# State space stage: side projections cut into three parts, delta moved to the logarithms, the gate's copy one place later

**Trace summary.** One profiled execution on the slowest core, in us unless ns is written; L12 is line 12 of the kernel. 1 busy time (PEld: TensorE's weight loads), 2 busy tenths in 40 slices (PEclk: granted clock), 3 DMA queues, 4 the chain that ended last, 5 costly groups with the idle time before them and its releaser, 6 DMA issues. The chain is left out here.

```text
span 982.7 us, 11038 instructions
## 1 busy us (share of the span) xinstructions
PE 725.0 (74%) x3706; PEld 497.1 (51%) x3706; DVE 600.3 (61%) x1012; ACT 370.2 (38%) x753; POOL 313.8 (32%) x370
## 2 busy tenths in 40 slices
PE   2974787788997796689329577699678898676970
PEld 1763544344432686578217344365345454565860
DVE  4974454665730585544357776698878998672323
ACT  3411044335663232033105645666443554121320
POOL 2142122201111210600330044468645677133005
PEclk9997677679986796989759879799989999767995
DMA  4858033020000601255310000000032000013434
GB/s 161 276 58 121 13 51 51 1 34 2 1 1 1 257 1 34 85 188 177 107 38 0 1 0 1 0 1 1 2 153 104 1 0 1 33 36 116 150 118 128
DMA packets 36104, 61.52 MB, mean 63 GB/s; under 512 B 7266, under 2 KB 27106, under 8 KB 34482
## 3 DMA queue, kind: packets, MB, share of 16 engines
q1 hardware_dynamic: 32978, 52.43, 18.9%
q0 software_dynamic: 3072, 8.39, 2.8%
HBM read 35.32 MB, written 17.43 MB: 54 GB/s over the span
## 5 line engine op out<-in xcount | busy, mean ns | idle before, releaser
L1267 PE MATMUL PS<-FB,C 128*128 128x512 f32 x256 | 136.2, 632 | 5.2 <-DVE FB L1915 4.9
L1362 ACT ACTIVATE FA<-PS 128x512 f32<-128x512 f32 (+3 forms) x192 | 80.3, 498 | 71.5 <-PE PS L1038 70.9
L2029 POOL TENSOR_TENSOR FB<-FB,RBF 128x512 f32<-128x512 f32 x51 | 65.9, 1291 | 86.1 <-DVE FB L1906 86.1
L511 PE MATMUL PS<-C,FB 128*128 128x128 f32 x250 | 44.8, 303 | 57.0 <-DVE FB L1571 38.3
L1992 POOL TENSOR_SCALAR_AFFINE_SELECT FA<-FA 128x128 f32<-128x128 f32 x128 | 36.3, 294 | 132.9 <-ACT FA L1362 130.9
L1639 DVE TENSOR_REDUCE FA<-PS 128x2 f32<-128x1024 f32 (+2 forms) x64 | 67.4, 1085 | 12.0 <-PE PS L1017 11.7
L2010 POOL DMA_INDIRECT FB<-GY,FB x32 | 30.6, 955 | 134.1 <-DMA GY<-FB 125.0
L1038 PE MATMUL PS<-RA 64*128 64x512 f32 (+3 forms) x192 | 64.5, 490 | 7.8 <-ACT FA L1362 6.2
L511 PEld LDWEIGHTS PS<-C,FB 128*128 128x128 f32 x250 | 35.4, 157 | 68.7 <-DVE FB L1571 39.5
L1161 PE MATMUL PS<-WE,FB 128*128 x248 | 61.3, 391 | 0.0
L1267 PEld LDWEIGHTS PS<-FB,C 128*128 128x128 f32 x256 | 47.3, 203 | 25.5 <-issue 13.0
(11 more groups left out here) (260 smaller groups left out, 1635.7 us busy)
## 6 DMA issues: line engine op xcount, KB each, us to landing
WE<-in_wr SPq DMA_DIRECT2D x8, 1536.0 KB, 11.4
FB<-GX SPq DMA_DIRECT2D x14, 512.0 KB, 4.7
GY<-FB SPq DMA_DIRECT2D x14, 512.0 KB, 3.2
RA<-RA SPq DMA_DIRECT2D x48, 128.0 KB, 4.8
GX<-FA SPq DMA_DIRECT2D x1, 3968.0 KB, 13.9
FA<-in_w SPq DMA_DIRECT2D x2, 1024.0 KB, 7.1
FA<-in_qkvo SPq DMA_DIRECT2D x1, 1536.0 KB, 18.8
FB<-in_we SPq DMA_DIRECT2D x4, 384.0 KB, 3.8
```

The lines of the kernel that those rows point to most:

```text
L511: return pe.matmul(out, in_, ident, start=True, stop=True, is_transpose=True)
L1267: pe.matmul(bank(m), ident, shc[k % 4], start=n == 0, stop=n == DN - 1).then_inc(*yad.inc(ch, n, m))
L1362: act.activation(PT[n % 12][:, c0:], bank(4 + ring_no[(x, *a)] % 3)[:, c0:], ACT.Exp, scale=0.25).then_inc(*exd.inc(*a))
L2029: pool.tensor_tensor(shc[k % 4], sh[k % 5], Cs[(stc.no[ch, n] - 1) % 2], ALU.mult).then_inc(*cma.inc(ch, n, m))
```

**Starting point.**

| what | before |
|---|---|
| median of 3 runs | 984.59 us (979.93 to 988.1) |
| the profiled execution | 983.99 us, span 982.7 us |
| mean granted TensorE clock | 0.845 of full speed |
| TensorE matmul busy | 725.0 us (74%) |
| VectorE busy | 600.3 us (61%) |
| ScalarE busy | 370.2 us (38%) |
| GpSimd busy | 313.8 us (32%) |
| first to last scan | about 568.7 to 840 us of the span |

**Computes.**

```python
xz = einsum('bld,ed->ble', hidden, in_proj_weight)
x, z = xz[..., :di], xz[..., di:]                 # di = 512, l = 1024
x_conv = silu(causal_conv1d(x, conv1d_weight))
x_dbl = einsum('bld,ed->ble', x_conv, x_proj_weight)
dt_low, Bm, Cm = x_dbl split in 128, 16, 16
delta = softplus(einsum('blr,dr->bld', dt_low, dt_proj_weight) + dt_proj_bias)
deltaA = exp(einsum('bld,dn->lbdn', delta, -exp(A_log)))   # dn = 16
dBu = einsum('bld,bln,bld->lbdn', delta, Bm, x_conv)
h = deltaA * h + dBu ; y = sum over n of h * C              # scan over l
y = (y + x_conv * D) * silu(z)
return einsum('bld,ed->ble', y, out_proj_weight)
```

**Patch.** Steps of side work are now lists of any length: one entry per unit. `xdt` and `xbc` (the projections to dt_low and to B and C) and `mo` (the first half's out-projection) are issued as three groups of four matmuls in three successive units, and the copy out of PSUM in the fourth. A new side step begins only when the one before is through; three-part ones begin at place 1 of eight, others that use bank 7 at places 2, 3 and 6. The four `du` steps, which make delta and its product with x_conv on VectorE, stand in the same unit as the four logarithms (`dtl`) instead of in the four units behind. ScalarE's copy of the gated output (formerly at `gate`) becomes a step `ghi` one unit behind VectorE's `gate`, and `glo` moves one unit further.

```diff
-def use(step, out):
-    return [step], [out]
+def use(step, out, parts=1):
+    return [[step + ((v,) if parts > 1 else ())] for v in range(parts)] + [[out]]
...
-    side = [([("xc2", ch, m)], None) for m in range(4)]
-    side += [use(("xdt", ch), ("dts", ch)), use(("xbc", ch), ("bct", ch)), use(("trb", ch), ("btx", ch))]
+    side = [[[("xc2", ch, m)]] for m in range(4)]
+    side += [use(("xdt", ch), ("dts", ch), 3), use(("xbc", ch), ("bct", ch), 3), use(("trb", ch), ("btx", ch))]
     for m in range(4):
-        side += [use(("dt", ch, m), ("dta", ch, m)), ([("dte", ch, m)], None)]
-    side += [([("dtl", ch)], None)] + [([("du", ch, m)], None) for m in range(4)]
+        side += [use(("dt", ch, m), ("dta", ch, m)), [[("dte", ch, m)]]]
+    side += [[[("dtl", ch)] + [("du", ch, m) for m in range(4)]]]
...
-    side = [use(("mo", 0, i), ("mox", 0, i)) for i in range(TC)]
+    side = [use(("mo", 0, i), ("mox", 0, i), 3) for i in range(TC)]
...
-        for late, x in ((SUM + 1, "gate"), (SUM + 2, "glo")):
+        for late, x in ((SUM + 1, "gate"), (SUM + 2, "ghi"), (SUM + 3, "glo")):
             if 0 <= k - late < n_units and units[k - late][1] == DN - 1:
                 out.append((x, units[k - late][0], units[k - late][2]))
         if held:
-            out += held
-            held = None
-        if side and (side[0][1] is None or u in (1, 2, 3, 6)):
-            now, held = side.pop(0)
-            out += now
+            out += held.pop(0)
+        elif side and (len(side[0]) == 1 or u == 1 or (len(side[0]) == 2 and u in (2, 3, 6))):
+            held = list(side.pop(0))
+            out += held.pop(0)
...
+                    c0, n = (0, P) if x == "xdt" else (P, 64)
+                    t = group(bank7(x, ch)[0:n, :], [q for k in range(4) for q in three([w[:, k, c0:c0 + n] for w in X3], [w[:, k, :] for w in XC2])][4 * v:4 * v + 4],
+                              start=v == 0, stop=v == 2)
+                    if v == 2:
+                        t.then_inc(*(xdd if x == "xdt" else xbd2).inc(ch))
...
-                elif x == "gate":
+                elif x == "ghi":
                     ch, m = a
                     act.wait_ge(*gtu.at(ch, m))
                     act.activation(XC2[0][:, m, :], uu[ch][:, m, :], ACT.Copy).then_inc(*gth.inc(ch, m))
```

More of the change, by code:

```diff
@@ L335, in enter_steps @@
     yield [("silu", ch)]
-def use(step, out):
-    return [step], [out]
+def use(step, out, parts=1):
+    return [[step + ((v,) if parts > 1 else ())] for v in range(parts)] + [[out]]
 def dt_side(ch):
-    side = [([("xc2", ch, m)], None) for m in range(4)]
-    side += [use(("xdt", ch), ("dts", ch)), use(("xbc", ch), ("bct", ch)), use(("trb", ch), ("btx", ch))]
+    side = [[[("xc2", ch, m)]] for m in range(4)]
+    side += [use(("xdt", ch), ("dts", ch), 3), use(("xbc", ch), ("bct", ch), 3), use(("trb", ch), ("btx", ch))]
     for m in range(4):
-        side += [use(("dt", ch, m), ("dta", ch, m)), ([("dte", ch, m)], None)]
-    side += [([("dtl", ch)], None)] + [([("du", ch, m)], None) for m in range(4)]
+        side += [use(("dt", ch, m), ("dta", ch, m)), [[("dte", ch, m)]]]
+    side += [[[("dtl", ch)] + [("du", ch, m) for m in range(4)]]]
     return side + [use(("tru", ch, i), ("dut", ch, i)) for i in range(TC)]
 def leave_side():
-    side = [use(("mo", 0, i), ("mox", 0, i)) for i in range(TC)]
+    side = [use(("mo", 0, i), ("mox", 0, i), 3) for i in range(TC)]
     for seg in norm_steps(5, 0):
[L357 to L360, removed]
+        side.append([[x] for x in seg] if seg[0][0] == "tr1" else [seg])
     return side
@@ L368, in dt_alone @@
         yield [("xc2", 0, m)]
-    for x in (("xdt", 0), ("xbc", 0), ("dts", 0), ("bct", 0), ("dt", 0, 0), ("dt", 0, 1), ("dta", 0, 0), ("trb", 0), ("dt", 0, 2), ("dta", 0, 1),
+    for x in (*(("xdt", 0, v) for v in range(3)), *(("xbc", 0, v) for v in range(3)), ("dts", 0), ("bct", 0), ("dt", 0, 0), ("dt", 0, 1), ("dta", 0, 0), ("trb", 0), ("dt", 0, 2), ("dta", 0, 1),
               ("dte", 0, 0), ("btx", 0), ("dt", 0, 3), ("dta", 0, 2), ("dte", 0, 1), ("dta", 0, 3), ("dte", 0, 2), ("dte", 0, 3), ("dtl", 0)):
@@ L387, in state_steps @@
     pairs = [(ch, n) for ch in range(NCH) for n in range(0, DN, 2)]
-    held = None
+    held = []
     out = [("bringC", 0, 1)]
     n_units = len(units)
-    for k in range(n_units + SUM + 3):
+    for k in range(n_units + SUM + 4):
         u = k % 8
@@ L412, in state_steps @@
         if held:
-            out += held
-            held = None
-        if side and (side[0][1] is None or u in (1, 2, 3, 6)):
-            now, held = side.pop(0)
-            out += now
+            out += held.pop(0)
+        elif side and (len(side[0]) == 1 or u == 1 or (len(side[0]) == 2 and u in (2, 3, 6))):
+            held = list(side.pop(0))
+            out += held.pop(0)
         yield out
         out = []
-    yield held or []
+    for last in held:
+        yield last
     assert not any(sides)
@@ L610, in build @@
         xcd = sig("s_xc2", of("xc2"))
-        xdd, xbd2 = sig("s_xdt", of("xdt")), sig("s_xbc", of("xbc"))
+        xdd, xbd2 = (sig(n_, [x[1:2] for x in plan if x[0] == w and x[2] == 2]) for n_, w in (("s_xdt", "xdt"), ("s_xbc", "xbc")))
         dth, dtl = sig("s_dt_hi", of("dts")), sig("s_dt_lo", of("dts"))
@@ L631, in cmd @@
             return (cmb_ if n % 2 else cma).at(ch, n, m)
-        gth, gtl = sig("s_gate_hi", of("gate")), sig("s_gate", of("glo"))
+        gth, gtl = sig("s_gate_hi", of("ghi")), sig("s_gate", of("glo"))
         gtu = sig("s_gate_u", of("gate"))
-        mod, mox = sig("s_mo", of("mo")), sig("s_mo_x", of("mox"))
+        mod, mox = sig("s_mo", [x[1:3] for x in plan if x[0] == "mo" and x[3] == 2]), sig("s_mo_x", of("mox"))
         mol, mlx = sig("s_mol", [(i,) for i in range(TC)]), sig("s_mol_x", [(i,) for i in range(TC)])
@@ L1193, in tensor_program @@
                     group(bank(k % 4), [q for kk_ in range(2) for q in three([w[:, kk_, m * P:m * P + P] for w in W3], xn(kk_, ch))]).then_inc(*ind.inc(ch, m))
[L1194 to L1205, removed]
+                elif x in ("xdt", "xbc"):
+                    ch, v = a
+                    if v == 0:
+                        if x == "xdt" and ch == 0:
+                            pe.wait_ge(*mws.at(4))
+                            pe.wait_ge(*xno.at(4, 1, 1))
+                        claim7(x, ch)
+                        pe.wait_ge(*xcd.at(ch, 3))
+                    c0, n = (0, P) if x == "xdt" else (P, 64)
[3 more added lines that the diff above has]
+                        t.then_inc(*(xdd if x == "xdt" else xbd2).inc(ch))
                 elif x == "dt":
@@ L1268, in tensor_program @@
                 elif x == "mo":
[L1269 to L1273, removed]
+                    _, i, v = a
+                    if v == 0:
+                        wait7("mo", 0, i)
+                        if i == 0:
+                            pe.wait_ge(*gtl.at(0, 3))
+                    t = group(bank(7)[:, 0:D], [q for k in range(4) for q in three([y[:, k, i * P:i * P + P] for y in XC2], [w[:, k, :] for w in P3])][4 * v:4 * v + 4],
+                              start=v == 0, stop=v == 2)
+                    if v == 2:
+                        t.then_inc(*mod.inc(0, i))
                 elif x == "mol":
@@ L1287, in build @@
                   "dt": ("dta", dab), "trb": ("btx", btc), "tru": ("dut", dut)}
-        early7 = [x for x in plan if x[0] in after7 and x[1] == 0 and (x[0] in ("xdt", "xbc", "dt", "trb", "tru") or x in (("spB", 0, 1), ("spC", 0, 0)))]
-        ring7 = [x for x in plan if x[0] in after7 and x not in early7 and x[0] not in ("xn",)]
+        fills = [x[:-1] if x[0] in ("xdt", "xbc", "mo") else x for x in plan if x[0] in after7 and (x[0] not in ("xdt", "xbc", "mo") or x[-1] == 0)]
+        early7 = [x for x in fills if x[1] == 0 and (x[0] in ("xdt", "xbc", "dt", "trb", "tru") or x in (("spB", 0, 1), ("spC", 0, 0)))]
+        ring7 = [x for x in fills if x not in early7 and x[0] not in ("xn",)]
         def bank7(*here):
@@ L1296, in emptied @@
             out, done = after7[name]
-            assert plan.index((out, *key)) < plan.index(here)
+            assert plan.index((out, *key)) < plan.index(here if here in plan else here + (0,))
             pe.wait_ge(*(drl.at(key[1]) if name == "dt" and key[0] == 0 else done.at(*key)))
```

**After the run.** Faster: a run takes 1.1% less time than it did.

The kernel takes 975.18 us (median of 4 runs, 969.51 to 977.12) against 986.06 us before, measured anew beside it (median of 4, 979.93 to 988.1): a ratio of 0.9888, 95% interval 0.9853 to 0.9924. That is faster, by 1.1%.

The account below looks back on a forecast made before the run. VectorE, busy 9.94 of 10 us, was taken to set the state stage's pace; terms of 5, 4, 4, 5 and 2 us made 20, about 15 counted on as TensorE becomes the limit; 969 us predicted, range 960 to 979.

Parts of the forecast that it names:

- The gate: First half: ScalarE's copy holds it until VectorE makes the gate; the next scan waits 1.31 us, four times; 5 us back.
- Delta: At the logarithms VectorE idles 4.44 us; delta's products, moved behind the logarithms, fill that gap: about 4 us.
- The parts and the thinner spacing: Look-ahead of two units hides three-part projections: about 5 us at first projections, 4 at out-projections; thinner delta projections perhaps 2.
- The way to the other side: Block of delta: TensorE halves its clock, three more 10 us stretches cost about 8 each, about 993 us; slower chance 0.04.

**Why the prediction came out right, and where its sum was wrong.**

The prediction said 969 us and faster; the kernel took 975.18 us, 1.1% less than before (ratio 0.9888, 0.9853 to 0.9924). The main cause is the gate. With the gate's copy and low part moved alone, and nothing else of the change, the kernel was faster by 1.3% (ratio 0.9867, 0.9833 to 0.9900), and the stage, counted from its first scan to the first add of the last out-projection, fell from 281.08 to 270.32 us; the whole change brings it to 267.93. The prediction had the direction and a range that held, but that its sum came so near is luck: the gate gave 5.8 us more than its term, the parts and the spacing 12 us less than theirs. The chance of 0.74 was for a gain of over 1%, and 1.1% only just is one.

**The gate: foreseen at 5 us, measured at 10.76.** The mechanism was right. ScalarE runs its list in order; its copy stood ahead of the next exponentials and waited for VectorE's gate, and VectorE's scan then waited 1.31 us for those exponentials. The term was mis-sized. It took the four gates of the first half alone, 5.2 us of waits; the second half gave 2.7 us ahead of its last scan, and 0.6 us more came behind that. And it left out the low part on VectorE, 1.42 us before and 0.68 after for three of four in the first half: 2.2 us. With only the low part moved and the copy left in its place, the stage gained 3.83 us and waits of 0.71 to 1.31 us stayed. So the other 6.93 us came only when ScalarE's copy left its place too; the copy was not moved by itself.

Why the same low part took 1.42 or 0.68 us is read from the timeline: GpSimd's product began at 703.70, the low part at 704.11; the product ran for 1.28 us, to 704.98, and from there to the low part's end at 705.53 is not quite one undisturbed low part. After the change VectorE reaches it while GpSimd waits for a scan. The Trainium skill ("SBUF — State Buffer", section "Who interferes with whom") says that a VectorE instruction with two inputs in SBUF and a GpSimd instruction that reads SBUF exclude each other, and that the second to be issued waits. The trace agrees: 1.42 us behind a GpSimd product, 0.68 us without one.

**Delta: foreseen at 4 us, measured at 3.53 alone, but not for the reason given.** The prediction had the products fill the wait of 4.44 us at the logarithms. That wait did fall to 0.84 us when delta was moved alone; new waits of 1.89 and 1.70 us for the steps behind, which the spread-out products had covered, took it back (at the first of them TensorE was at half clock, see below), and VectorE's idle time between first and last scan stayed at 44.7 us. The gain is that delta's eight operations took 5.5 us in a block, in which GpSimd stands still, and 8.85 us between the scans in the kernel before, where half of them ran at 1.40 to 1.68 us beside GpSimd's products.

**The parts and the thinner spacing: foreseen at 5 + 4 + 2 = 11 us, measured as a loss.** This is the step that failed: that projections in three parts hide in TensorE's look-ahead, and so give back 5 us at the two first ones and 4 us at the out-projections. The waits that these terms were made from did not shrink. The two first projections made VectorE wait 2.63 + 4.03 = 6.66 us; now it is 2.18 + 1.52 and 2.19 + 1.52, 7.41 us. For the out-projections the sum took the 2.65 us behind the first as the price of each of the four; in fact the four made VectorE wait 2.65, 0.59 and 2.81 us, 6.05 in all, and now, in four groups of eight units instead of one, 4 x 2.18 = 8.72 us. From scan 72 to scan 112 (counted from 0), which holds the out-projections and nothing of gate and delta, the kernel took 79.45 us before and takes 80.40.

The cut itself helps, and less than foreseen: with the order of the whole change, parts take 3.63 us less than the same projections uncut (267.93 against 271.56 us). But they come with an order of their own, one step at a time and each projection at place 1 of eight, and that order costs 4.67 us (271.56 against 266.89 us with uncut projections in the old order, gate and delta moved in both). Net, the stage with gate and delta moved is 1.04 us shorter without the parts, and parts and order by themselves, with delta and the gate as before, made the kernel slower (ratio 1.0073, 1.0041 to 1.0105).

Why the look-ahead hid so little is read from TensorE's timeline after the change, around an out-projection (with one row of ScalarE):

```profile
740.84 0.71 ACT L1505 ACTIVATE RBF<-FB,SM 128x512 f32<-128x512 f32 x1
741.50 0.50 PE L1242 MATMUL PS<-XN,HOT 128*128 128x512 f32 x1 [1.21 <-DVE FB L1918]
741.84 1.02 PE L1265 MATMUL PS<-FB,C 128*128 128x512 f32 x2
742.30 0.68 PE L504 MATMUL PS<-RB,W1Q 128*128 128x256 f32 x1
742.82 0.28 PE L504 MATMUL PS<-RB,W2Q 128*128 128x256 f32 x1
742.94 0.40 PE L504 MATMUL PS<-RB,W1Q 128*128 128x256 f32 x2
743.18 0.61 PE L1254 MATMUL PS<-RBF,FB 128*128 128x128 f32 x4
743.62 0.61 PE L1254 MATMUL PS<-RBF,XNF 128*128 128x128 f32 x4
```

The row at 741.50 is the spreading of C for the next odd state. It stands at place 1 of eight, where every projection in parts begins, and waits until VectorE has used the bank, so TensorE has just been held to VectorE's pace. Then come the first part and the next scan's input (L1254, to 744.23), and the scan starts at 744.32, 1.68 us late. (The scan's own row names an exponential of ScalarE, but the one that this scan reads, RBF, was done at 741.55; its input came last.) Whole projections point the same way: at place 1 a first projection cost 4.03 us before the change and 4.06 us uncut in the new order, while at place 6, where the kernel before had the other one, it cost 2.63 us and 0.48 us behind that. This does not account for all of the 4.67 us: 2.18 of them lie from scan 72 to scan 112, with the out-projections, 1.53 ahead of scan 60 and 0.96 between. Place 1 and the rule of one step at a time were not run apart, so how they share the loss stays open.

**TensorE's clock: feared for long, and seen as a short wait.** The way to the other side was that a block of delta drops the clock to half for three stretches of 10 us, about 8 us each. The stretch with the block has a mean of 0.83 of full clock and the next one 1.00; in the kernel before, the stretch behind the logarithms stood at 0.50, under products that kept VectorE busy. The short dip is not free. After the change TensorE stood still for 4.33 us in the block, and then four matmuls took 1.09 us instead of 0.60, two matmuls with the identity 1.92 instead of 1.02 and the next scan's input 1.27 instead of 1.05. That is 1.6 us more, an estimate from these rows, and enough for the 1.25 us that the scan waited. With delta moved alone, the next scan's input took 1.91 us instead of 1.06 behind the block, and the scan waited 1.89 us.

**One reading was too high.** The prediction took VectorE as busy 9.94 of 10 us in steady work. The stretches of 10 us on either side have 8.74 and 8.79; in each group of eight scans there VectorE waits about 1.26 us for an exponential.

Of the forecast 20 us, cut to 15 for TensorE, the stage gave 13.15: 14.2 us from gate and delta, less 1.0 us lost to the parts and their order.

**What to carry to other kernels.**

An operation that only copies another engine's result should stand in its engine's list where that result is already there; standing one place too early it holds up everything behind it, and here moving it, with the low part that follows, was worth most of the gain. When work is cut to hide it, the cut and the order that it forces are two changes: measure them apart, since here the first saved 3.6 us and the second cost 4.7. Waits show only part of a gain; compare also the durations of the same operation at its two places.

**What the runs showed of the hardware that was not expected.**

The same VectorE operation on 128x512 elements took 0.66 to 0.69 us, or 1.40 to 1.68 us where it began 0.4 to 0.6 us behind a GpSimd product. In the kernel before, GpSimd's own product behind the low part took 1.71 us instead of 1.30, so the delay goes both ways.

Twelve matmuls of an out-projection that were busy for 2.00 us in one group (1.47 us in another kernel) were busy for 3.11 us in three groups with other matmuls between them, both at full clock. The row for each (the kernel before, then after) gives the stretch, its length, and the busy time and count of matmuls and weight loads, clock, DMA share and GB/s:

```profile
733.00:736.00 3.00, 2.00 (x12) 1.58 (x12) 1.00 1.00 426
```

```profile
741.00:747.50 6.50, 3.11 (x12) 1.85 (x12) 1.00 0.01 3
```

Ends of matmuls are modelled in the profile, so the difference is a hint of a cost per group and no measure of it; the run with uncut projections shows that it doesn't outweigh what the cut hides.
